# A vision tower on one core: column attention's head joined into one step

### What does this kernel compute?

```python
h = h + _L3_attn_ref(_layernorm(h, axis=-1), L3_attn_Wq, L3_attn_Wk, L3_attn_Wv)

def _L3_attn_ref(x, Wq, Wk, Wv):
    q = x @ Wq.T
    k = x @ Wk.T
    v = x @ Wv.T
    n = x.shape[1]
    d_k = x.shape[2]
    mask = jnp.triu(jnp.ones((n, n), dtype=x.dtype), k=1)
    scale = jnp.asarray(1.0 / math.sqrt(d_k), dtype=x.dtype)
    s = (jnp.einsum('bnd,bmd->bnm', q, k) - (1.0 - mask) * 10000000000.0) * scale
    s = jax.nn.softmax(s, axis=1)
    return jnp.einsum('bnm,bmd->bnd', s, v)
```

### Which lines change?

All six steps become one. The two weights stand side by side in one tile, so that one product per chunk gives q in rows 0 to 63 of a bank and k in rows 64 to 127; VectorE copies k, then ScalarE q. GpSimd clears `FA` at the start. ScalarE copies the values and blanks the padded tokens in its copy. The normalisation's last multiplication is cut in three chunks, so that the turn, the copies and the products follow chunk by chunk. The loops of the core are as they were, with a few waits added.

```diff
-                 (W["gWq"][:, :], A["L3_attn_WqT"]), (W["gWk"][:, :], A["L3_attn_WkT"]), (W["gWv"][:, :], A["L3_attn_WvT"]),
+                 (W["gWqk"][:, 0:64], A["L3_attn_WqT"]), (W["gWqk"][:, 64:128], A["L3_attn_WkT"]), (W["gWv"][:, :], A["L3_attn_WvT"]),
...
-            normed()
-            x64 = xT[0:64]
-            q, k = FA[0:64, 0, :], FA[0:64, 1, :]
-            feature_products(2, lambda g, c: [(W[("gWq", "gWk")[g]][:, :], chunk(x64, c))], copy_chunk([q, k], 64), on="scalar", clear=[FA[64:128, :, :]])
             q, k = FA[:, 0, :], FA[:, 1, :]
-            token_products(64, lambda t: [(tile(x64, t), W["gWv"][:, :])],
-                           lambda t0, t1, tiles: nc.vector.tensor_copy(vv[:, t0:t1, 0:64], tiles))
-            mask_pad_values(vv[:, NT - 1, 0:64])
...
                 @block.tensor
                 def _(pe):
+                    turn(pe, xn, normed, turned)
+                    for c in range(NC):
+                        low_landed(pe, c, x_low)
+                        nc.tensor.matmul(PS[:, 3 + c, 0:CW], W["gWqk"][:, :], chunk(xT[0:64], c), start=True, stop=True).then_inc(product, 1)
+                    for t in range(NT):
+                        last = nc.tensor.matmul(O(t), tile(xT[0:64], t), W["gWv"][:, :], start=True, stop=True)
+                        if t in (TPB - 1, NT - 1):
+                            last.then_inc(product, 1)
+
                     def weigh(j):
+                        if j == 0:
+                            pe.wait_ge(valued, 2)
                         pe.wait_ge(divided, j + 1)
...
+                        if j == 0:
+                            pe.wait_ge(cleared, 1)
+                        pe.wait_ge(k_taken, j // 3 + 1 if j != 1 else NC)
                         for c in range(nb):
+                            pe.wait_ge(q_taken, c + 1 if j == 0 else NC)
...
+                @block.gpsimd
+                def _(pool):
+                    nc.gpsimd.memset(FA[64:128, :, :], 0.0).then_inc(cleared, 1)
+                    pool.wait_ge(cleared, 1)
+                    raise_variance(pool, variance)
+
                 @block.vector
                 def _(dve):
                     link = chain(dve, linked)
+                    normalise_chunks(dve, link, h[:, :, :], xn[:, :, :], variance, normed, True, 1e-5)
+                    take_low(dve, turned, x_low)
+                    for c in range(NC):
+                        dve.wait_ge(product, c + 1)
+                        nc.vector.tensor_copy(chunk(k[0:64], c), PS[64:128, 3 + c, 0:CW]).then_inc(k_taken, 1)
 
                     def divide(j):
+                        if j == 0:
+                            dve.wait_ge(valued, 1)
+                        elif j == NT - 1:
+                            dve.wait_ge(valued, 2)
...
                 @block.scalar
                 def _(act):
+                    for c in range(NC):
+                        act.wait_ge(product, c + 1)
+                        act.wait_ge(k_taken, c + 1)
+                        nc.scalar.activation(chunk(q[0:64], c), PS[0:64, 3 + c, 0:CW], ACT.Copy).then_inc(q_taken, 1)
+                    act.wait_ge(product, NC + 1)
+                    nc.scalar.activation(vv[:, 0:TPB, 0:64], PS[0:PT, 6, :].rearrange("p (t d) -> p t d", d=D), ACT.Copy).then_inc(valued, 1)
+                    act.wait_ge(product, NC + 2)
+                    nc.scalar.activation(vv[:, NT - 1, 0:64], PS[0:PT, 7, 0:D], ACT.Copy, scale=real_row[:, :]).then_inc(valued, 1)
                     for j in range(NT):
```

More of the change, by code:

```diff
@@ L92, in build @@
         for name, cols in (("cq", 64), ("ckv", 64), ("lq", 64), ("lqs", 64),
-                           ("lk", 64), ("lks", 64), ("lv", 64), ("lcv", 64), ("gWq", 64), ("gWk", 64), ("gWv", 64), ("fv", 32), ("fo", 64), ("router", 8)):
+                           ("lk", 64), ("lks", 64), ("lv", 64), ("lcv", 64), ("gWqk", 128), ("gWv", 64), ("fv", 32), ("fo", 64), ("router", 8)):
             W[name] = sb("w_" + name, [64, cols])
@@ L2052, in column_attention @@
         def column_attention():
-            normed()
-            x64 = xT[0:64]
-            q, k = FA[0:64, 0, :], FA[0:64, 1, :]
-            feature_products(2, lambda g, c: [(W[("gWq", "gWk")[g]][:, :], chunk(x64, c))], copy_chunk([q, k], 64), on="scalar", clear=[FA[64:128, :, :]])
             q, k = FA[:, 0, :], FA[:, 1, :]
-            token_products(64, lambda t: [(tile(x64, t), W["gWv"][:, :])],
-                           lambda t0, t1, tiles: nc.vector.tensor_copy(vv[:, t0:t1, 0:64], tiles))
-            mask_pad_values(vv[:, NT - 1, 0:64])
-            with step("scores", "maxed", "raised", "divided", "summed", "linked") as (block, scores, maxed, raised, divided, summed, linked):
+            with step("linked", "variance", "normed", "turned", "x_low", "cleared", "product", "q_taken", "k_taken", "valued",
+                      "scores", "maxed", "raised", "divided", "summed") as (
+                    block, linked, variance, normed, turned, x_low, cleared, product, q_taken, k_taken, valued,
+                    scores, maxed, raised, divided, summed):
                 def banks(j):
```

### What does the profiler show before the change?

How to read it: one execution, slowest core, us unless ns; L and a number is a source line. 1 busy time by engine, 2 the same in 40 slices (tenths; PEclk the granted TensorE clock), 3 DMA queues, 4 the chain that set the end, 5 groups by cost and what they waited for, 6 DMA issues and landing times. The chain is left out here.

```text
span 8700.1 us, 113162 instructions
## 1 busy us (share of the span) xinstructions
PE 6597.4 (76%) x38053; PEld 3400.6 (39%) x38053; DVE 4870.3 (56%) x11480; ACT 3518.9 (40%) x8202; POOL 1175.4 (14%) x1713
## 2 busy tenths in 40 slices
PE   4797776968678776778669786696867877677876
PEld 2243443434434433344334343343443434333433
DVE  2485544755367644766348564484635764467634
ACT  1164422735246342444335452373423634245432
POOL 0021101210022101111011110121001210112101
PEclk9898767978679787888778886797867978678877
DMA  1210012000020001200012001200102000120001
GB/s 49 59 26 1 19 29 67 16 15 21 13 67 16 15 21 33 55 8 16 20 43 52 1 16 33 67 16 7 26 16 67 16 15 21 26 61 8 15 20 34
DMA packets 239844, 245.35 MB, mean 28 GB/s; under 512 B 75228, under 2 KB 184096, under 8 KB 239040
## 3 DMA queue, kind: packets, MB, share of 16 engines
q1 hardware_dynamic: 229984, 221.70, 11.1%
q10 hardware_dynamic: 9216, 15.77, 0.7%
HBM read 158.74 MB, written 77.24 MB: 27 GB/s over the span
## 5 line engine op out<-in xcount | busy, mean ns | idle before, releaser
L833 DVE TENSOR_REDUCE partmax<-PS 114x1 f32<-114x342 f32 x5760 | 2620.8, 505 | 699.3 <-PE PS L707 555.0
L796 ACT ACTIVATE P<-PS 114x342 f32<-114x342 f32 x4192 | 1626.7, 460 | 1284.8 <-PE PS L727 880.2
L707 PE MATMUL PS<-k_pair,q_pair 96*114 96x342 bf16 (+1 forms) x1584 | 618.3, 436 | 339.6 <-PEq L52 188.2
L743 PE MATMUL PS<-P,vv 114*32 114x342 f32 x8384 | 823.8, 468 | 0.0
L796 ACT ACTIVATE gates<-PS 114x342 f32<-114x342 f32 x1424 | 553.0, 461 | 203.4 <-PE PS L727 173.5
L707 PE MATMUL PS<-FB 96*114 96x342 bf16 (+1 forms) x1584 | 541.4, 359 | 13.1 <-DVE partmax L833 11.6
L707 PEld LDWEIGHTS PS<-k_pair,q_pair 96*114 96x114 bf16 (+1 forms) x1584 | 247.2, 157 | 686.5 <-DVE partmax L833 327.6
L727 PE MATMUL PS<-q_pair,k_pair 99*114 99x342 bf16 (+1 forms) x1584 | 501.7, 327 | 0.0
L939 PE MATMUL PS<-xT,gammaT 64*85 64x342 f32 (+1 forms) x1152 | 458.6, 513 | 55.5 <-POOL FB L999 49.8
L707 PE MATMUL PS<-tmp 96*114 96x342 bf16 (+1 forms) x1296 | 482.3, 411 | 17.5 <-DVE partmax L833 14.6
L727 PE MATMUL PS<-FB 99*114 99x342 bf16 (+1 forms) x1584 | 461.5, 323 | 8.1 <-ACT P L796 4.1
(11 more groups left out here) (445 smaller groups left out, 10664.1 us busy)
## 6 DMA issues: line engine op xcount, KB each, us to landing
P<-scr_w SPq DMA_DIRECT2D x384, 171.0 KB, 3.2
scr_qa<-parts SPq DMA_DIRECT2D x16, 384.8 KB, 5.6
scr_ka<-P SPq DMA_DIRECT2D x16, 384.8 KB, 6.9
scr_qa<-parts SPq DMA_DIRECT2D x24, 256.5 KB, 8.6
scr_ka<-P SPq DMA_DIRECT2D x24, 256.5 KB, 7.8
q_pair<-scr_qa SPq DMA_DIRECT2D x32, 192.4 KB, 3.8
tmp<-scr_qa SPq DMA_DIRECT2D x32, 192.4 KB, 5.4
scr_qa<-parts SPq DMA_DIRECT2D x8, 769.5 KB, 9.3
```

The source lines that it names most:

```text
L707: last = nc.tensor.matmul(o[:, 0:CW], q[0:rows_a, t // 3, PT * (t % 3):PT * (t % 3) + PT], chunk(k[0:rows_a], kc), start=True, stop=not (m ...
L743: last = nc.tensor.matmul(accumulator(s, u), vv[:, j, 32 * v:32 * v + 32], ring(m, u), start=(j == 0), stop=(j == n_keys(stages[s][1]) - 1))
L796: nc.scalar.activation(ring(m, u), PS[0:PT, n % 3, 0:CW], ACT.Exp).then_inc(raised, 1)
L833: nc.vector.tensor_reduce(part[:, s % 2, row_of(u), t % 3, kc:kc + 1], PS[0:PT, 3 + n % 3, 0:CW], AX.X, ALU.max).then_inc(taken, 1)
```

### What were the times without the change?

| what | value |
|---|---|
| median of 3 runs | 8705.44 us (8696.64 to 8716.82) |
| the profiled execution's own time | 8701.68 us |
| its span in the trace | 8700.1 us |
| granted TensorE clock, mean | 0.803 |
| busy: TensorE, VectorE, ScalarE, GpSimd | 76%, 56%, 40%, 14% of the span |

### What was predicted before the run?

The prediction took column attention's head, in an image loop whose steps end in all-engine barriers, to come off the end almost whole: 80 us over eight images plus 7 us for the clock gave 8618 us, range 8592 to 8640 us.

### Did it help?

The edit saved 0.92% of the run time.

The changed kernel takes 8625.29 us (median of 4 runs, 8620.65 to 8632.60), the kernel before 8709.74 us beside it (4 runs): a ratio of 0.9908, 95% interval 0.9896 to 0.9921. That is 84.5 us less.

A forecast was written before the change was run, and what follows sets the result against it.

The forecast's parts named there:

- 5.46 us of arithmetic: Start of column attention's head, first reduction to first normalised values: stays 5.46 us, with the clearing on an idle engine.
- the pattern: Column attention's head: first product follows the first normalised chunk by 2.26 us, as in the next layer, at 1137.09 us.
- 3.5 us of products: q and k in the head: the joined product needs six passes, about 3.5 us, where twelve took 7.07 us.
- 3.71 us of values: Values' products in the head, after q and k: 3.71 us as before, ending at 1144.3 us, when the scores start.
- a gain of 10.0 us an image: Column attention's head: scores start about 10.0 us earlier than before, 80 us over eight images.
- added 7 us: Start of the scores: gapless TensorE work may raise the clock earlier; a quarter of 27 us counted, 7 us.
- the term for the head: Column attention's head, first reduction to first score: about 10.0 us less per image, 80 us over eight.

### Why was the prediction right, and where its terms were off?

**The main cause.** The kernel is 84.5 us faster (ratio 0.9908, 0.9896 to 0.9921), above all because in each of eight images column attention's head, from its first reduction to its first score, fell from 24.96 to 15.72 us: 9.24 us an image, 73.9 us in all. A program on one core, whose layers are separated by barriers, has nothing else to do in that time. Two parts of the change made it. With the steps joined but q and k still computed by separate products the head took 19.31 us, so joining the steps, with the chunks and the copies on other engines that it brings, is worth 5.65 us an image; the joined product brought the other 3.59 us. With the joined product alone in the old six steps the head took 22.11 us, 2.85 us less than before; there an additional copy by ScalarE kept TensorE waiting 0.46 us longer.

**What the barriers cost.** These are lines of the kernel before, first image: the turn and the first products, with the idle time of TensorE ahead of them in brackets, and the last work of the steps behind.

```profile
1136.52 1.89 PE L473 MATMUL PS<-ident,xn 114*64 114x114 f32 x9 [8.35 <-PEq L52]
...
1138.99 0.15 DVE L490 COPY xT<-xT 64x1 f32<-64x1 f32 x1
...
1140.16 3.65 PE L389 MATMUL PS<-xT,w_gWq 64*64 64x342 f32 x6 [1.75 <-PEq L52]
...
1147.27 0.45 ACT L496 ACTIVATE FA<-PS 64x342 f32<-64x342 f32 x1 [0.69 <-PE PS L389]
...
1151.80 0.82 DVE L2060 COPY vv<-PS 114x512 f32<-114x512 f32 x2 [12.66 <-PE PS L404]
1153.36 0.25 DVE L856 TENSOR_SCALAR vv<-vv,real_row 114x64 f32<-114x64 f32 x1 [0.73 <-PEq L52]
```

TensorE stood idle 1.75 us ahead of the products, 1.21 us ahead of the values and 2.18 us ahead of the scores, each time until a barrier let it go. Not all of that is the barrier: a step also waits for the last copy. From the last work of a step to the first of the next it was 1.02 us ahead of the products (from 1139.14), 0.72 ahead of the values (from 1147.72), and 0.74 and 0.72 on the two sides of the multiplication that blanks the padded tokens; the other 1.94 us are copies and that multiplication, for which TensorE no longer stands idle. The turn began 1.69 us after the last multiplication of the normalisation had begun; cut in chunks it begins 0.41 us after. The difference is 1.28 us, and the sum 1.75 + 1.21 + 2.18 + 1.28 = 6.42 us. Less the 0.84 us told of next it is 5.58, and 5.65 was measured. One barrier put back between the values' copies and the scores cost 1.58 us an image, 1.05 us of it from the end of the last copy to the first score.

**The terms of the sum.** The prediction put the first product 7.72 us behind the head's start: 5.46 us of arithmetic as before, and 2.26 us for the pattern that the next layer's head has. Then came 3.5 us of products and 3.71 us of values, and so a gain of 10.0 us an image, 80 us. Three of these terms came out close: the pattern took 2.27 us, the products 3.58 and the values 3.52. The six passes into 128 columns thus took 0.60 us each, the twelve into 64 columns 0.59 (7.03 us in the kernel with the steps joined and separate products), so that halving their number halved their time. The step that failed is that the arithmetic stays at 5.46 us because the clearing of `FA` moves to an engine that is idle there. The arithmetic took 6.36 us. GpSimd was idle, but the clearing, 1.80 us from the head's start, held up VectorE: a multiplication of nine numbers per row took 1.01 us instead of 0.17 and ended with it (1135.47 and 1135.44 us). So the first product came 8.63 us behind the head's start, and the gain in the head was 73.9 us. With the clearing moved behind GpSimd's power, which gives the inverse root, the multiplication took 0.17 us and the head 14.82 us. The reduction beside the clearing kept its 0.76 us. The Trainium skill, page "SBUF — State Buffer", section "Who interferes with whom", says that VectorE and GpSimd share a pair of ports which the first to come holds for its whole instruction, that `tensor_scalar` can need it and `tensor_reduce` never does on this chip; the trace agrees, with 1.01 us beside the clearing for the one and 0.76 us for the other.

**The clock.** The prediction added 7 us because TensorE comes to the scores without a gap, so that its clock might rise earlier over their first 6.80 us. (It priced a full clock there at 3.4 us an image; by the mean of 0.54 that it quotes, 6.80 x 0.46 gives 3.1 us.) In the first pair of profiles the core, from the first score to the layer's end, is indeed 17.9 us less over eight images (466.0 to 448.1 us), and the rest of the program 10.7 us more. But the reason given is not borne out. The opening of the core did not get shorter: from the first score to the first maximum it was 5.91 us on average before and 6.32 us after, and 5.60 and 6.06 us in a second profile of each. Nor does a start without a gap go with a short core. With the steps joined and q and k in separate products, and with the clearing moved, TensorE also comes without a gap, and the cores took 471.5 and 472.7 us; in the old steps with the joined product alone it has gaps of about 2 us ahead of it, and they took 451.3 us (one execution each). The changed kernel profiled a second time took 461.1 us there, 13.0 us more than the first time, with the head the same.

Nor did an earlier rise go with a shorter core. These are stretches of the changed kernel (length; busy time of PE, PEld, DVE, ACT, POOL; clock): in the first image the end of the head and the start of the core, then the start of the core in the last image.

```profile
1140.44:1149.40 8.96, 8.96 (x34) 6.96 (x34) 3.61 (x9) 1.63 (x4) 0.00 (x0) 0.50 0.00 0
1149.40:1154.85 5.45, 5.45 (x11) 3.16 (x11) 0.00 (x0) 1.80 (x3) 0.00 (x0) 0.50 0.00 0
1154.85:1171.92 17.07, 10.46 (x61) 7.36 (x60) 6.06 (x18) 4.21 (x10) 0.00 (x0) 1.00 0.00 1
...
8353.45:8356.97 3.52, 3.52 (x7) 2.04 (x7) 0.00 (x0) 1.81 (x3) 0.00 (x0) 0.50 0.00 0
8356.97:8363.80 6.83, 4.39 (x26) 3.14 (x25) 2.37 (x6) 1.74 (x4) 0.00 (x0) 1.00 0.00 0
8363.80:8370.63 6.83, 5.67 (x18) 3.88 (x18) 0.99 (x4) 0.64 (x2) 0.00 (x0) 0.50 0.01 2
```

In the first image the clock rose 5.45 us after the first score and stayed at 1.0 for 17.07 us, and the core took 53.55 us; in the last it rose after 3.52 us, fell back to 0.5 after 6.83 us, and the core took 59.17 us. In the two profiles of each kernel the rise came over 5 us after the first score in 12 of 16 cores of the changed kernel and in 2 of 16 of the kernel before. That goes with the shorter cores, but what makes the rise come late is not shown: with the clearing moved and no gap it did in 1 of 8 cores, in the old steps with their gaps and the joined product in 7 of 8.

**How far this reaches.** The head alone, 73.9 us, lies inside the interval of the measured ratio (69 to 91 us of 8709.74). When the same two kernels were compared once more, the changed one was 90.8 us faster in the median (0.9898, 74 to 103 us of 8716.86), and there the head alone is at the lower edge. In three other kernels too the median fell by more than the head explains: by 16.5 us more with the steps joined and separate products, 18.3 us more with the joined product alone, 12.7 us more with one barrier put back; with the clearing moved it fell by 2.6 us less. So part of what is above the head, about 10 us in the first comparison, may last; but the four share their runs of the kernel before, and in each the head alone lies inside the interval of its ratio or within 2 us of its edge. It can't be split between chance and a lasting effect of where each image's clock changes fall: in two profiles each the cores took 448.1 and 461.1 us after, 466.0 and 470.0 us before. That stays open. That the predicted gain of 87 us lay so near the measured 84.5 was in part luck: the term for the head was 6 us too large, while about 10 us came from outside the head, where 7 had been put for a reason that did not hold.

### What carries over to other kernels?

Where steps end in barriers and one chain runs through them, most of the gain of joining them stands in the trace before: it is TensorE's idle time that a barrier ends (here 5.14 us, where joining won 5.65), plus what chunks let start earlier, less what the work put on other engines holds up. Halve the passes of the engine that then runs without a gap, and ask of every filler put on an idle engine which operation of its neighbour it will run beside. Judge a change of under one per cent by the stretch it acts on, in several executions: here the stretch repeated to 0.1 us over eight images, while one unchanged kernel's core moved by 13 us.

### What did the runs show of the hardware?

- One list of instructions, that of column attention from its first score to its end (a few waits apart the same in every kernel here), took 53.5 to 60.4 us as the granted clock changed, with a mean clock of 0.79 in the shortest and 0.67 in the longest. Over all 64 passes of eight profiles a core whose opening, from first score to first maximum, took 5.09 to 5.29 us (the clock rose early) lasted 59.1 to 60.4 us; one whose opening took 6.06 to 6.76 us lasted 53.5 to 58.1 us; a single one of 6.79 us lasted 59.1 us; those between, 5.35 to 5.95 us, lasted 56.8 to 60.0 us. So an early rise did not shorten the whole. In all 35 passes in which the clock rose 2.7 to 4.7 us after the first score it fell back after 6.8 us, and they lasted 58.9 us on average; in 27 of the 29 in which it rose after 5.2 to 6.2 us it stayed up for 13.7 or 17.1 us, and the 29 lasted 56.5 us on average. The Trainium skill, page "TensorE: Matmul & The Clock Gate", Part 1, says that the chip's watch on TensorE's activity "doesn't reset when your kernel starts", so that the same kernel can find its clock rise at different places; the two profiles of the changed kernel agree, with a rise 5.58 us after the first score of the second image in the one and 3.55 us in the other.
- In the first image of the changed kernel TensorE worked 8.96 us without a gap ahead of the first score, all of it at a granted clock of 0.50, the lower level, 1.2 GHz; the clock rose only after 5.45 us more of such work on the scores. In the kernel before twelve passes of 64 rows and 64 columns, 7.07 us of work, ran at 0.50 throughout.
